# A mixture-of-experts router whose last two chunks are routed singly, with its scatters, fills and first loads spread out, and earlier first products in the next stage

**Trace summary.** How to read it: one execution, slowest core, us unless ns; L and a number is a source line. 1 busy time by engine, 2 the same in 40 slices (tenths; PEclk the granted TensorE clock), 3 DMA queues, 4 the chain that set the end, 5 groups by cost and what they waited for, 6 DMA issues and landing times.

```text
span 1576.8 us, 23586 instructions
## 1 busy us (share of the span) xinstructions
PE 1336.3 (85%) x8074; PEld 727.1 (46%) x8090; DVE 1202.2 (76%) x1740; ACT 1027.1 (65%) x1732; POOL 914.7 (58%) x476
## 2 busy tenths in 40 slices
PE   6786596578578888888888889999999999999987
PEld 2344486233123333333333455555555555555553
DVE  2895353486799999999997688888888888888862
ACT  4464254687545555555553688888888888888863
POOL 0356244000799899899983566665556566656540
PEclk9875699897789999999999999999999999999999
DMA  3301221200443434336531212011212111211100
GB/s 118 92 12 33 58 67 51 77 1 12 98 113 91 103 100 103 93 99 181 157 109 36 48 28 48 20 43 28 48 28 48 28 43 33 48 41 34 36 21 27
DMA packets 71069, 96.76 MB, mean 61 GB/s; under 512 B 13683, under 2 KB 32422, under 8 KB 70694
## 3 DMA queue, kind: packets, MB, share of 16 engines
q1 hardware_dynamic: 68646, 90.51, 22.3%
q0 software_dynamic: 2304, 4.74, 0.9%
HBM read 63.73 MB, written 8.41 MB: 46 GB/s over the span
## 4 chain that ended last, share of the span: by engine, by line
PE 47%; DVE 12%; ACT 11%; issue 7%; POOL 2%; DMA 0%; SPq 0%; DVEq 0%; ACTq 0%; POOLq 0%
PE at_two L1883 7%; DVE ssm_state L1562 6%; PE glu_bank L1819 5%; PE at_one L1979 4%; PE ssm_bank L1250 4%; DVE ssm_seen L1571 4%; ACT home_dt L2088 4%; PE glu_bank L1800 4%; PE at_two L1861 3%; PE at_two L1913 3%; PE at_one L1891 3%; PE glu_bank L1845 2%; PE ssm_bank L1284 2%; POOL ssm_dbu L1465 1%; PE ssm_bank L1247 1%
## 5 line engine op out<-in xcount | busy, mean ns | idle before, releaser
L1465 POOL TENSOR_TENSOR ssm_dbu<-ssm_dtu,ssm_b_all 128x1024 f32<-128x1024 f32 x128 | 297.7, 2359 | 29.8 <-DVE home_dt L1526 29.4
L2098 POOL TENSOR_TENSOR at_direct<-at_direct,home_u 128x1024 f32<-128x1024 f32 x64 | 151.0, 2359 | 274.9 <-DVE home_u L2189 274.9
L1391 ACT ACTIVATE ssm_bank<-home_dt,ssm_decay 128x512 f32<-128x512 f32 x256 | 174.6, 690 | 152.5 <-DVE ssm_state L1562 151.0
L1250 PE MATMUL ssm_bank<-ssm_seen,ident 128*128 128x512 f32 x512 | 247.3, 607 | 27.8 <-DVE ssm_seen L1571 23.4
L1250 PEld LDWEIGHTS ssm_bank<-ssm_seen,ident 128*128 128x128 f32 x512 | 96.4, 194 | 146.1 <-issue 85.4
L1562 DVE TENSOR_TENSOR_SCAN ssm_state<-ssm_bank,ssm_carry,ssm_dbu 128x512 f32<-128x512 f32 x128 | 155.7, 1265 | 9.4 <-ACT ssm_bank L1391 9.4
L1562 DVE TENSOR_TENSOR_SCAN ssm_state<-ssm_bank,ssm_dbu 128x512 f32<-128x512 f32 x128 | 147.9, 1206 | 15.3 <-ACT ssm_bank L1391 7.8
L2103 POOL TENSOR_TENSOR home_z<-home_z,at_inv 128x1024 f32<-128x1024 f32 x64 | 121.4, 1897 | 18.7 <-DVE at_inv L2200 18.7
L1883 PE MATMUL at_two<-home_u,at_hs 128*128 128x512 f32 x256 | 125.7, 614 | 7.7 <-ACT at_kT L2026 5.5
L2226 DVE TENSOR_REDUCE at_peak<-at_scores 128x8 f32<-128x1024 f32 x64 | 78.2, 1222 | 62.3 <-PE at_scores L1946 51.0
L2109 POOL TENSOR_TENSOR at_direct<-at_direct,at_rnorm 128x1024 f32<-128x1024 f32 x64 | 121.8, 1903 | 0.2
(11 more groups left out here) (248 smaller groups left out, 3094.6 us busy)
## 6 DMA issues: line engine op xcount, KB each, us to landing
ssm_b_all<-ssm_b_rows SPq DMA_DIRECT2D x128, 256.0 KB, 3.4
at_v_mix<-at_v SPq DMA_DIRECT2D x112, 128.0 KB, 2.3
ssm_c_all<-ssm_b_rows SPq DMA_DIRECT2D x40, 256.0 KB, 3.7
at_hs<-branch SPq DMA_DIRECT2D x64, 128.0 KB, 2.3
moe_w<-in_moe_w SPq DMA_DIRECT2D x16, 256.0 KB, 6.0
gru_scan<-moe_to_experts SPq DMA_DIRECT2D x40, 64.5 KB, 1.8
x<-in_x SPq DMA_DIRECT2D x8, 256.0 KB, 3.7
branch<-moe_from_experts SPq DMA_DIRECT2D x8, 256.0 KB, 5.1
```

Source lines behind the costliest of these rows:

```text
L1250: last = nc.tensor.matmul(bank[Y0 + half][:], ident[:], seen[:, n % 2, half], start=False, stop=n == STATES - 1)
L1391: nc.scalar.activation(bank[DA0 + half][:], chunk_of(dt[:, half], t), ACT.Exp, scale=decay[:, half, n:n + 1]).then_inc(r[f"da{half}"], 1)
L1465: nc.gpsimd.tensor_tensor(dbu[:, i % RING], dtu[:, t % 2], b_all[:, i % B_RING:i % B_RING + 1, :].broadcast_to([P, 2, CH]), ALU.mult).then ...
L2098: nc.gpsimd.tensor_tensor(direct[:, n % TURNED], direct[:, n % TURNED], crossed[n % 2], ALU.add).then_inc(s["added"], 1)
```

**Timings so far.**

| | before |
|---|---|
| median of 3 runs | 1578.76 us |
| profiled execution, its time / its span | 1578.67 / 1576.8 us |
| TensorE busy | 1336.3 us (85%) |
| VectorE busy | 1202.2 us (76%) |
| ScalarE busy | 1027.1 us (65%) |
| GpSimd busy | 914.7 us (58%) |
| mean granted clock | 0.94 |

**Task.**

```python
x = x + min_gru(layernorm(x))          # two layers, scans over time
x = x + experts(layernorm(x))
x = x + mamba_and_mlp(layernorm(x))
x = x + attention(layernorm(x))

def experts(x):                        # E = 8 experts, one per token
    logits = xf @ router_w + router_b
    top1 = argmax(logits, -1)
    h = gelu(einsum('td,edf->etf', xf, W1) + b1[:, None])
    y = einsum('etf,efd->etd', h, W2) + b2[:, None]
    return einsum('te,etd->td', one_hot(top1, E), y)

def mamba(x):
    u, z = split(x @ in_proj.T)
    u = silu(conv4(u) + conv_b)
    dt, Bm, Cm = split(u @ x_proj.T)   # "B/C products"
    dt = softplus(dt @ dt_proj.T + dt_proj_b)
    # s = s * exp(dt * A) + dt * u * B_t ; y = s . C_t
    ...
```

**Change tried.**

- Router fronts are (0, 1), (2, 3), (4, 5), (6,), (7,) in place of four pairs. The two single ones use banks of their own (two of them the minGRU's); chunk 6 is centred at the minGRU's last step but one, and all the rest of both follows in the last step. The sigmoid table is not loaded again behind the third front.
- GpSimd's four scatters of a chunk go two between the minGRU's two operations of a step and two behind them, for the first chunks; the last twelve go at the end.
- Four of the eight fills, and half of the loads of the first two groups, are issued by ScalarE's queue.
- The last group's result is formed in halves of two blocks, from two banks.
- Rows come back as `(p j)`, a run of four rows in each partition, in place of `(j p)`, and the transposes write strided.
- In the state-space stage the first B/C products wait for their own chunks of u instead of all, and ScalarE evacuates the first two ahead of the last Silu.

```diff
-                    for j in range(CH // P):
-                        last = nc.tensor.transpose(bank[RING + t % RING][:, j * P:(j + 1) * P], returned_rows(mem, t)[:, j],
-                                                   ident[:])
+                    to = bank[RING + t % RING][:].rearrange("q (p j) -> q j p", j=CH // P)
+                    for j in range(CH // P):
+                        last = nc.tensor.transpose(to[:, j], returned_rows(mem, t)[:, j], ident[:])
...
+            between(b * 2 + k)
...
+FRONTS = ((0, 1), (2, 3), (4, 5), (6,), (7,))
+PAIRS_OF_CHUNKS = 3
...
+    TURN, ROUTE = (0, 0, 0, 2, 4), (1, 1, 1, 3, 1)
...
-        for e in range(E):
+        for e in range(E // 2):
...
-            for j in range(GROUP):
+            for j in range(GROUP if n >= 2 else GROUP // 2):
...
-            sp.dma_start(returned_rows(mem, t), from_experts[t * CH:(t + 1) * CH].rearrange("(j p) d -> p j d", p=P)
+            sp.dma_start(returned_rows(mem, t), from_experts[t * CH:(t + 1) * CH].rearrange("(p j) d -> p j d", p=P)
...
+            if r == LAST_STEP_OF_GRU - 1:
+                centring(3, 0)
+            if r == LAST_STEP_OF_GRU:
+                route(3)
+                centring(4, 0)
+                turn(3, 0)
+                rank(3)
+                route(4)
+                turn(4, 0)
+                rank(4)
 
         gru.tensor_program(behind)
-        for r in range(GRU_STEPS, GRU_STEPS + 2):
-            behind(r)
...
-            if following(GRU_STEPS) != p:
+            if p < PAIRS_OF_CHUNKS - 1:
                 act.preload_act_table_set("sigmoid_and_others")
...
+            if r == LAST_STEP_OF_GRU:
+                varied(3)
+                squared(4, 0)
+                turned(3, 0)
+                varied(4)
+                turned(4, 0)
...
         act.preload_act_table_set("gelu_and_others")
+        act.wait_ge(s["filled_to"], 1)
+        for e in range(E // 2, E):
+            at = act.value_load(fill_start[0:1, e:e + 1], min_val=0, max_val=E * REGION - P)
+            act.dma_start(to_experts[bass.ds(at, P)], empty[:, 0]).then_inc(s["filled"], 16)
+        act.wait_ge(s["cleared"], 16 * (SPARE_BLOCKS // GROUP))
+        act.wait_ge(s["filled"], 16 * E)
+        act.wait_ge(s["start"], 1)
+        act.wait_ge(s["scattered"], 16 * TOKEN_TILES)
+        for n in range(2):
+            for j in range(GROUP // 2, GROUP):
+                at = act.value_load(block_start[0:1, n * GROUP + j:n * GROUP + j + 1], min_val=0,
+                                    max_val=E * REGION + (SPARE_BLOCKS - 1) * P)
+                act.dma_start(slot_rows[:, n % 2, j], to_experts[bass.ds(at, P)]).then_inc(loaded[n % 2], 16)
...
+        def between(r):
+            if ending(r) is not None:
+                scatter(ending(r), 0, 0, PER // 2)
+            if ended(r) is not None:
+                scatter(ended(r), 1, 0, PER // 2)
+
         def behind(r):
             if ending(r) is not None:
-                scatter(ending(r), 0)
+                scatter(ending(r), 0, PER // 2, PER)
             if ended(r) is not None:
-                scatter(ended(r), 1)
+                scatter(ended(r), 1, PER // 2, PER)
+            if r == LAST_STEP_OF_GRU:
+                scatter(2, 1, 0, PER)
+                scatter(3, 0, 0, PER)
+                scatter(4, 0, 0, PER)
...
+            if r == LAST_STEP_OF_GRU:
+                choose(3)
+                place(3)
+                choose(4)
+                place(4)
...
-        result(PAIRS - 1, 1)
+        dve.wait_ge(s["emptied"], freed(2 * PAIRS - 1))
+        for of, first in ((5, 0), (4, GROUP // 2)):
+            dve.wait_ge(s["down"], done(BLOCKS - GROUP + first + GROUP // 2 - 1))
+            blocks_of = slice(first, first + GROUP // 2)
+            nc.vector.tensor_tensor(out_rows[:, 1, blocks_of],
+                                    bank[of][:].rearrange("p (j d) -> p j d", j=GROUP)[:, blocks_of],
+                                    b2_now[:, GROUP:][:, blocks_of], ALU.add).then_inc(s["out"], 1)
...
-            pe.wait_ge(s["z"], done(2 * SEQS - 1))
-            pe.wait_ge(s["u"], done(2 * SEQS - 1))
+            pe.wait_ge(s["z"], done(2 * SEQS - 2))
...
+                    pe.wait_ge(s["u"], done(t))
...
+                else:
+                    reduced(0)
```

More of the change, by code:

```diff
@@ L384, in scalar_program, with gpsimd_program @@
         steps(act, step, CHUNKS, 3)
-    def gpsimd_program(behind):
+    def gpsimd_program(between, behind):
         prime(pool, "off")
@@ L538, in experts @@
     empty = sb("empty", [P, GROUP, ROW])
[L539 to L543, removed]
+    all_logits = sb("logits", [P, PAIR * PER, E])
+    all_best = sb("best", [P, PAIR * PER])
+    going = {n: sb(f"going{n}", [P, E, 1 + n * PER]) for n in (1, PAIR)}
+    chosen, earlier = ([sb(f"{name}{p}", [P, E, 1 + len(of) * PER]) for p, of in enumerate(FRONTS)]
+                       for name in ("chosen", "earlier"))
     rows = sb("rows", [P, TOKEN_TILES, ROW])
-    placed = sb("placed", [P, PAIRED, E])
-    own_slot = sb("own_slot", [P, PAIRED])
+    all_placed = sb("placed", [P, PAIR * PER, E])
+    all_own_slot = sb("own_slot", [P, PAIR * PER])
     slots = sb("slots", [P, TOKEN_TILES], U32)
@@ L586, in opening @@
         p, phase = divmod(r - OPENING, 2)
-        return p if phase == 0 and 0 <= p <= LAST_PAIR else None
+        return p if phase == 0 and 0 <= p < PAIRS_OF_CHUNKS else None
     def following(r):
@@ L643, in centring @@
         def centring(p, k):
-            t = p * PAIR + k
+            t = FRONTS[p][k]
             pe.wait_ge(gru.x_done, done(t))
[L647 to L653, removed]
+            if p == 3:
+                for name in "fed gate keep".split():
+                    pe.wait_ge(gru.s[name][0], done(LAST_CHUNK))
+            elif k == 1:
+                pe.wait_ge(s["placed"], p)
+            elif 1 <= p < 3:
+                pe.wait_ge(s["rows"], FRONTS[p][0])
@@ L655, in route @@
+            nc.tensor.matmul(bank[(TURN[p], ROUTE[p])[k]][:], centre[:], x[:, t * CH:(t + 1) * CH],
+                             start=True, stop=True).then_inc(s["centred"], 1)
         def route(p):
-            pe.wait_ge(s["squared"], (p + 1) * PAIR)
+            pe.wait_ge(s["squared"], FRONTS[p][-1] + 1)
             if p == 0:
                 pe.wait_ge(small, 16 * SMALL)
-            for k in range(PAIR):
+            if p == 4:
+                pe.wait_ge(s["placed"], 3)
+            for k, t in enumerate(FRONTS[p]):
@@ L661, in route @@
                 for j in range(PER):
                     n = k * PER + j
-                    last = nc.tensor.matmul(of_variance[:, n:n + 1], square[:, k, j * P:(j + 1) * P], mean[:, 0:1],
-                                            start=True, stop=True)
+                    last = nc.tensor.matmul(of_variance(p)[:, n:n + 1], square[:, t % 2, j * P:(j + 1) * P],
+                                            mean[:, 0:1], start=True, stop=True)
             last.then_inc(s["variance"], 1)
-            for k in range(PAIR):
+            for k, t in enumerate(FRONTS[p]):
@@ L667, in route @@
                 for j in range(PER):
-                    last = nc.tensor.matmul(of_logits[:, k * PER + j], centred[:, k, j * P:(j + 1) * P], router[:],
-                                            start=True, stop=True)
+                    last = nc.tensor.matmul(of_logits(p)[:, k * PER + j], centred[:, t % 2, j * P:(j + 1) * P],
+                                            router[:], start=True, stop=True)
             last.then_inc(s["logits"], 1)
         def turn(p, k):
+            t = FRONTS[p][k]
@@ L674, in turn @@
             if k == 1:
-                pe.wait_ge(s["rows"], p * PAIR + 1)
+                pe.wait_ge(s["rows"], t)
             for j in range(PER):
-                last = nc.tensor.transpose(bank[TURN][:, j * P:(j + 1) * P], centred[:, k, j * P:(j + 1) * P], ident[:])
+                last = nc.tensor.transpose(bank[TURN[p]][:, j * P:(j + 1) * P], centred[:, t % 2, j * P:(j + 1) * P],
+                                           ident[:])
             last.then_inc(s["turned"], 1)
@@ L682, in rank @@
             pe.wait_ge(s["earlier"], p + 1)
[L683 to L687, removed]
+            nc.tensor.matmul(of_rank(p, 1).rearrange("p j e -> p e j"), ones[:], earlier[p][:],
+                             start=True, stop=False, skip_group_check=True)
+            nc.tensor.matmul(of_rank(p).rearrange("p j e -> p e j"), before[:], chosen[p][:, :, 1:],
+                             start=False, stop=True, skip_group_check=True).then_inc(s["ranked"], 1)
         def behind(r):
@@ L737, in _ @@
                     to = bank[4 + g][:, j * P:(j + 1) * P]
+                    if i >= BLOCKS - GROUP // 2:
+                        if i == BLOCKS - GROUP // 2:
+                            pe.wait_ge(s["out"], done(b * 2))
+                        to = bank[4][:, j * P:(j + 1) * P]
```

(40 more changed lines are left out.)

107 lines of the change are left out of this document (54 added, 53 removed).

**Forecast.** The prediction took a serial chain, not any engine's throughput, to bound the kernel where the change acts. Its terms, 12.5 + 2 + 1 + 2.5 = 18 us, gave 1560.5 us, with 8 chances in 10 between 1553 and 1569 us.

**Outcome.** Faster: a run takes 1.2% less time than it did.

| | before | after |
|---|---|---|
| median | 1578.38 us (4 runs) | 1559.66 us (4 runs, 1557.43 to 1561.11) |
| ratio | | 0.9876, 95% interval 0.9856 to 0.9895 |
| profiled execution, its time / its span | 1578.67 / 1576.8 us | 1561.11 / 1559.3 us |
| GpSimd busy | 914.7 us | 914.4 us |
| TensorE busy | 1336.3 us | 1342.3 us |

The kernel is 18.7 us faster by the medians; the 1578.38 us are the three runs told of above and a fourth. The granted clock was about 0.94 in every run of this document but one, of the last experiment, which took 1655.40 us at 0.82 and stays out of its ratio. No engine does noticeably less work (GpSimd 0.3 us, TensorE 6.0 us more); what went is waiting.

What follows compares the result with a forecast made beforehand.

Steps and rivals of the forecast that it cites:

- The scatters: Router's end: sixteen scatters run without a gap from about 137 us, ending near 157.5 instead of 165.1, about 7.5 us earlier.
- The loads on two queues: Ahead of the experts: first eight loads on two queues save four issues of 1.31 us, 5.2 us, ahead of group one.
- The fills: Between router and experts: the fills, halved in length, end before the scatters do; no separate size given.
- The stores: Experts' end: GpSimd waits 2.33 us for the last result; two stores issued early save about 2 us.
- The row runs: Rows coming back from the experts: runs four times as long shorten the eight issues, 5.40 us, by an estimated 1 us.
- The state-space stage: TensorE idles 9.64 us; making first B/C products and their evacuation in that gap takes about 2.5 us off the path.
- Everything behind these places shifts as a block: All stages behind the changed places: they move earlier together; no separate gain or loss counted.
- The feared case: Routing: ScalarE's issues or two serial fronts keep GpSimd waiting, added work delays the last Silu; gains cancel, about 1581 us.

Runs made afterwards that it cites:

- the last experiment: Kernel with chunk 7's front pulled ahead, plus the bf16 B/C copies of chunks 2 to 7 moved from ScalarE to VectorE: 1561.37 us, ratio 0.9883.

**Why the prediction was right.**

The change made the kernel 18.7 us faster (1578.38 to 1559.66 us), and the prediction said 18. **The main causes are two serial stretches that became shorter: by about 10.3 us between the router and the experts, where GpSimd's gap of 7.03 us shrank to 0.93 us and half of the first loads went to a second queue, and by about 7.1 us ahead of the state-space stage's dt work, where a chain of products, waits and evacuations left the path.** Both places were forecast; their sizes were not. The first was put at 12.5 us, the second at 2.5 us, and it is luck that the errors nearly cancelled.

The marks used below: a front is the routing work of a pair or of a single chunk. The last x add is GpSimd's adding of the minGRU's output for the last chunk to x, with which the last front begins. The second group's transposes are those of the second four blocks loaded, which TensorE does ahead of the experts' first product. The last Silu is ScalarE's last operation on u, and the first Abs its first on dt.

- **The scatters: right, 7.5 us predicted, 7.28 measured** (the last one ends at 157.81 us instead of 165.09). The step was that GpSimd would run sixteen scatters without a gap. It did, but for 0.93 us. What made it so is seen in the rows: a front is hardly shorter than before, 17.1 us from the start of the last x add to the last slots against 17.5; but only four scatters of 1.26 us stand behind the last slots instead of eight, which is 5.06 of the 7.28 us, and the last x add starts 1.83 us earlier. The prediction gave about 1 us to the scatters' being split, two on each side of a minGRU step's work. With four in a row again the last x add started at 137.73 us, against 133.7 to 135.7 us in the ten profiles with the split, and the last scatter ended at 159.10 us, 0.4 to 2.8 us later.
- **The loads on two queues: right in mechanism, 5.2 us predicted, 4.18 measured.** From the first load to the second group's transposes the kernel now needs 5.44 us instead of 9.62; with the loads alone put back on one queue it needed 9.68 us and took 1563.46 us. The prediction's 1.31 us a load was a mean over sixteen, and a wait of 3.5 us for VectorE stands among the last of them; with one queue the first eleven loads took 1.05 us each. The Trainium skill, in "DMA: Bandwidth & Descriptors", section "Issuing engines are not separate DMA queues", says that issuing from several engines saves only the time that the sequencer takes to start each transfer; this case agrees, with four issues of about 1.05 us saved.
- **The time behind the last scatter: missed, -1.13 us.** The prediction let the first load follow the last scatter as before, 2.56 us behind its end, without saying so. It took 3.69 us, and 3.2 to 4.8 us in the other profiles with fills on two queues. It was 3.7 to 4.8 us in the seven where the fills were issued 0.2 us before that end, and 3.2 to 3.5 us in the three where they were issued 1.0 to 1.9 us before it, so late fills go with a longer time; but with eight fills on one queue, issued 0.7 to 0.9 us before, it was 2.6 to 2.7 us. The cause stays open. The Trainium skill, in "DMA: Bandwidth & Descriptors", section "Anatomy of one DMA — SWDGE (gpsimd) path", puts most of about 2 us of fixed cost down to the receipt of the write. No run here shows which part of the 2.56 or 3.69 us is the receipt, or why the time grew.
- **The fills: right.** They were issued before the scatters ended, if only by 0.2 us, and the loads waited for a scatter. With all eight on one queue the loads waited for the fills, 6.25 us behind the last scatter's end.
- **The stores: right, 2 us predicted, 2.03 measured.** With the last result whole again, GpSimd waited 2.32 us and the stretch from the last product to the last store was 6.29 us instead of 4.27.
- **The row runs: right at their mark, 1 us predicted and 1.03 measured, but nothing resolved in the time.** The issues fell by 1.75 us and the norm began 1.03 us earlier. The stretch from there to the last Silu took 1.70 us more in this profile (76.96 us against 75.26); that is within what it varies, 75.1 to 77.0 us in the nine profiles with the row runs and 75.2 to 76.4 in the five without. The evacuations now ahead of that Silu do not lengthen it: with the state-space part alone on the kernel before it was 75.16 us. With the old runs put back alone the kernel took 1561.74 us, within the spread.
- **The state-space stage: the mechanism right, the size wrong, 2.5 us predicted and 7.06 measured.** The prediction took 2.5 us off the path for the products and their evacuation, which is what ScalarE's four evacuations take by themselves (two of 0.68 us and two of 0.58). What it left out is ScalarE's waiting between them. Before, ScalarE waited 2.59 us for the first B/C product, 1.42 us for the second and 0.75 us for the dt product, 4.76 us in all, and evacuated for 2.3 us: 9.52 us from the start of the last Silu to the first Abs. Now 2.46 us are left, the Silu and the table load, and the evacuations stand where ScalarE waited 2.37 us for VectorE before. With this part alone undone the stretch was 9.0 us and the kernel took 1566.0 us; with this part alone on the kernel before it was 2.46 us and the kernel took 1570.52 us. The row that the prediction quoted, TensorE idle 9.64 us ahead of the products, showed how long the gap was, not what hung on its end: the rows that follow it would have.
- **"Everything behind these places shifts as a block": right as far as the profiles resolve.** The scan starts 18.73 us earlier, and from there to the end the kernel takes 1175.2 us against 1174.0.

So the sum 12.5 + 2 + 1 + 2.5 came out as 10.33 + 2.03 + 1.03 - 1.70 + 7.06 = 18.75 us at the first Abs.

The feared case, in which ScalarE's issues or the two fronts in series keep GpSimd waiting, did not come: chunk 6's slots were there at 144.2 us while GpSimd scattered chunks 4 and 5 until 147.1 us.

**What the parts are worth alone.** The whole routing part (single fronts, split scatters, fills and first loads on two queues) on the kernel before gave a ratio of 0.9943 (9.0 us), the state-space part alone 0.995 (7.9 us). The single fronts alone gave nothing that the runs resolve: 1580.49 us over ten runs, ratio 1.0006 (0.9989 to 1.0022). Their 6.6 us at the last scatter shrank to 3.2 us at the first load, because eight fills on one queue then ended last. In the one profile taken of it the rest was gone when the scan began, in stretches where the change does nothing; why is not shown.

**What to carry to other kernels.**

Price a wait that goes by the whole chain hanging on its end, up to the next instruction that did not depend on it; the idle time in front of one engine (9.64 us here, of which 7.06 went) is not its size. When work behind a last result is serial, halving the last portion pays by what is left to do behind it (5.06 us here), even if the portion itself becomes no quicker, and only together with the next wait in line does it reach the end: here the fills held back 3.4 of 6.6 us. Small parts are read at marks in the trace, since the time of one kernel here moves by 2 to 6 us, at times by 11, with nothing changed.

**What the hardware showed unasked.**

- Stretches with the same instructions differ in length from profile to profile, and the longest at the lowest granted clock of TensorE: from the first Abs to the scan 34.5 us at 0.80 (seven profiles), 35.5 us at 0.79 (one), 36.2 us at 0.74 to 0.79 (four, one of them with six copies moved to VectorE), 37.8 us at 0.73 (two). The clock alone does not give the length: 36.2 us is found at 0.74 and at 0.79. In the kernel before the granted clock is 0.50, the lower of the two levels (1.2 GHz), from 137 to 178 us, where TensorE is busy for 15.18 of 41.00 us, and 0.97 (all but always 2.4 GHz) in the experts' 87 us behind it, where it is busy 82.06 us. From the scan's start to the end, the profiles of unchanged code range from 1173.3 to 1176.7 us. Such steps are as large as several parts of this change.
- In the tail one scatter takes GpSimd 1.26 us, in every profile; the loads that wait for the last one leave 2.6 us behind its end in the kernel before, and 3.2 to 4.8 us with the fills on two queues.
- A load of 256 KB takes its queue 0.68 us to issue with runs of 512 bytes and 0.46 us with runs of 2 KB (5.40 and 3.65 us for eight); of the 1.75 us saved 1.03 us arrived at the first transposes, ahead of which all engines wait for each other (`nc.all_engine_barrier()`).
